# Softmax denominators by column groups, with the low-rank logits and the attended halves moved

## The diff under test

There are four parts. (1) The denominators: before, each of eight 128 x 128 pieces of `p_sum` was the stationary operand and `ones` of 8 columns streamed; after, a 128 x 32 block of ones is the stationary operand in one of four column groups, and 256 columns of `p_sum` stream through each. `p_sum` holds only the first seven tiles, and the eighth, still in `prob[1]`, streams as a second accumulated term. VectorE copies the 128 x 256 result to SBUF (`den_wide`), TensorE transposes it in two 128 x 128 pieces, and the reciprocal reads from there. (2) The attended halves are issued in the order 1, 0, and only half 0 waits for the second `kwT` half; the `c_in` transposes wait for both halves of `x3` and stand before the new transposes. (3) In the low-rank stage, the logits' addition and maximum stand after the first `bn_stats` of the first layer norm instead of after its whole statistics; `low` is multiplied by the unnormalised exponentials, 1/sum is applied in the output's addition, and the constant LORA in the prepared weights. (4) ScalarE, not VectorE, evicts the second half of the first turned `xn_1`.

```diff
-        ones = sb("ones", [P, T])
+        ones = sb("ones", [P, 32])
...
                         elif kind == "low":
-                            last = nc.vector.tensor_copy(lowT[:, 4 * i:4 * i + 4, 0:HR],
-                                                         s[:, :].rearrange("p (t e) -> p t e", t=4))
+                            last = nc.vector.tensor_scalar(lowT[:, 4 * i:4 * i + 4, 0:HR],
+                                                           s[:, :].rearrange("p (t e) -> p t e", t=4), LORA, None, ALU.mult)
...
+        den_wide = xnT[:, 0:2, :].rearrange("p t c -> p (t c)")
...
-        low = sb("low", [P, HR])
+        low = attn
...
+                        act.wait_ge(xnT_done[1], nth(2, c, 2))
+                        nc.scalar.activation(tile4(xnT, 1), shared[1][:, :], ACT.Identity).then_inc(xnT_b_ready[1], 1)
...
-                            act.wait_ge(p_summed, nth(7, a, (-1, 0, 1)[s] if s < 3 else s - 2))
+                            act.wait_ge(p_summed, nth(6, a, (0, 0, 1)[s] if s < 3 else s - 2))
...
-                def statistics(steps, i, b, src):
+                def statistics_first(i, b, src):
 
                     dve.wait_ge(shift_ready[i], nth(1, b - 1, 1))
                     nc.vector.bn_stats(stat[i][:, 0:6], src[:, half(0)])
+
+                def statistics_rest(steps, i, src):
+
                     steps.chain(dve, nc.vector.bn_stats(stat[i][:, 6:12], src[:, half(1)]))
                     nc.vector.memset(var_eps[i][:, :], EPS)
                     steps.chain(dve, nc.vector.bn_aggr(mean_var[i][:, :], stat[i][:, :]))
                     nc.vector.tensor_scalar(neg_mean[i][:, :], mean_var[i][:, 0:1], -1.0, None, ALU.mult)
                     nc.vector.tensor_tensor(var_eps[i][:, :], mean_var[i][:, 1:2], var_eps[i][:, :], ALU.add).then_inc(var_ready[i], 1)
 
+                def statistics(steps, i, b, src):
+                    statistics_first(i, b, src)
+                    statistics_rest(steps, i, src)
+
                 def row_maximum(a, t):
 
...
+                def denominators_inverse(a):
+                    dve.wait_ge(den_cols_done, nth(1, a, 1))
+                    dve.wait_ge(den_turned, nth(2, a - 1, 2))
+                    nc.vector.reciprocal(den_inv[:, :].rearrange("p (g j) -> p g j", j=2),
+                                         scores[1][:, half(1)][:, 0:2 * P].rearrange("p (j g r) -> p g j r", j=2, g=4)[:, :, :, 0]
+                                         ).then_inc(den_inv_ready, 1)
+
...
-                    if chain:
-                        dve.wait_ge(low_done, nth(1, c - 1, 1))
-                        transposed_half(1, c)
...
-                            if s >= 2:
-                                dve.wait_ge(p_summed, nth(7, a, s - 1))
+                            if 2 <= s < T - 1:
+                                dve.wait_ge(p_summed, nth(6, a, s - 1))
                                 nc.vector.tensor_tensor(p_sum[:, :], p_sum[:, :], prob[s % 2][:, :], ALU.add).then_inc(p_summed, 1)
                         if chain and s == 0:
                             half_of_x2(c, 0)
...
                             dve_chain.chain(dve, nc.vector.reciprocal(r_inv[1][:, :], r_sum[1][:, :]))
                     if chain:
 
-                        for h in range(2):
-                            dve.wait_ge(att_done, nth(2, c, h + 1))
+                        for h in (1, 0):
+                            dve.wait_ge(att_done, nth(2, c, 2 - h))
                             nc.vector.scalar_tensor_tensor(res[:, half(h)], shared[h][:, :], r_inv[1][:, :], res[:, half(h)],
                                                            ALU.mult, ALU.add).then_inc(x3_ready, 1)
                     if chain:
...
                         statistics(dve_chain, 3, c, res)
                     if attend:
                         dve.wait_ge(den_done, nth(1, a, 1))
-                        dve.wait_ge(den_turned, nth(2, a - 1, 2))
-                        nc.vector.reciprocal(den_inv[:, :], scores[1][:, 0:T * T].rearrange("p (t e) -> p t e", t=T)[:, :, 0]
-                                             ).then_inc(den_inv_ready, 1)
+                        nc.vector.tensor_copy(den_wide, scores[1][:, 0:2 * P]).then_inc(den_wide_ready, 1)
                     if prepare:
                         for h in range(2):
+                            if attend and h == 1:
+                                denominators_inverse(a)
                             dve.wait_ge(q_hi_ready, nth(2, b, h + 1))
                             nc.vector.scalar_tensor_tensor(q_hl[DQK:P, half(h)], scores[0][0:DQK, half(h)], bqk_col[0:DQK, :],
                                                            q_hl[0:DQK, half(h)].bitcast(F32), ALU.add,
                                                            ALU.subtract).then_inc(q_ready, 1)
+                    if attend and not prepare:
+                        denominators_inverse(a)
+                    if prepare:
                         for h in range(2):
                             dve.wait_ge(cT_hi_ready, nth(2, b, h + 1))
                             nc.vector.tensor_tensor(tile4(cT_lo, h), shared[h][:, :], tile4(cT_hi, h).bitcast(F32),
...
                         x1_half(a, 1)
                     if attend:
                         dve.wait_ge(x1_ready, nth(2, a, 2))
-                        statistics(dve_attend, 1, a, x1)
-                        dve_attend.end()
+                        statistics_first(1, a, x1)
                     if chain:
 
                         dve.wait_ge(low_done, nth(1, c, 1))
                         dve_chain.chain(dve, nc.vector.tensor_tensor(logit[:, :], shared[0][:, HR:HR + E], br_rows[:, :], ALU.add))
                         nc.vector.tensor_reduce(r_max[2][:, :], logit[:, :], AX_X, ALU.max, negate=True).then_inc(l_max_ready, 1)
+                    if attend:
+                        statistics_rest(dve_attend, 1, x1)
+                        dve_attend.end()
+                    if chain:
                         dve.wait_ge(l_exp_ready, nth(1, c, 1))
-                        dve_chain.chain(dve, nc.vector.reciprocal(r_inv[2][:, :], r_sum[2][:, :]))
-                        dve_chain.chain(dve, nc.vector.tensor_scalar(route1[:, :], r_exp[1][:, :], r_inv[2][:, :], LORA, ALU.mult, ALU.mult))
                         dve.wait_ge(lowT_done, nth(1, c - 1, 1))
                         nc.vector.tensor_tensor(low[:, :].rearrange("p (h r) -> p h r", h=E),
                                                 shared[0][:, 0:HR].rearrange("p (h r) -> p h r", h=E),
-                                                route1[:, :].unsqueeze(2).to_broadcast([P, E, R]), ALU.mult).then_inc(low_ready, 1)
+                                                r_exp[1][:, :].unsqueeze(2).to_broadcast([P, E, R]), ALU.mult).then_inc(low_ready, 1)
+                        nc.vector.reciprocal(r_inv[2][:, :], r_sum[2][:, :]).then_inc(lora_scale_ready, 1)
                     if prepare:
                         key_remainder(b, 0)
                     if chain:
...
                                                     ALU.subtract).then_inc(v_ready, 1)
                     if chain:
                         dve.wait_ge(stored, nth(16, c - 1, 16))
+                        dve.wait_ge(lora_scale_ready, nth(1, c, 1))
                         for h in range(2):
                             dve.wait_ge(out_done, nth(2, c, h + 1))
-                            nc.vector.tensor_tensor(result[:, half(h)], shared[h][:, :], res[:, half(h)], ALU.add).then_inc(out_ready, 1)
+                            nc.vector.scalar_tensor_tensor(result[:, half(h)], shared[h][:, :], r_inv[2][:, :], res[:, half(h)],
+                                                           ALU.mult, ALU.add).then_inc(out_ready, 1)
                         dve_chain.end()
 
                 iterations(dve, body)
...
                             transposes(0, kw, kwT_done)
                         if chain and s == 7:
                             pe.wait_ge(attnT_ready, nth(1, c, 1))
+                            pe.wait_ge(val_loaded, nth(16, c, 16))
+                            mm(shared[1][:, :], attnT[:, :], c_val[:, half(1)], start=True, stop=True).then_inc(att_done, 1)
                             pe.wait_ge(kwT_ready, nth(2, a, 2))
-                            pe.wait_ge(val_loaded, nth(16, c, 16))
-                            for h in range(2):
-                                mm(shared[h][:, :], attnT[:, :], c_val[:, half(h)], start=True, stop=True).then_inc(att_done, 1)
+                            mm(shared[0][:, :], attnT[:, :], c_val[:, half(0)], start=True, stop=True).then_inc(att_done, 1)
                         if prepare and s == 7:
                             pe.wait_ge(c_loaded, nth(16, b, 16))
                             pe.wait_ge(exp_ready, nth(8, a, 7))
...
```

(23 more changed lines are left out.)

## The computation

```python
def L0_xattn(xn, init):            # xn: 128 x 1024, init: the context, 128 x 1024
    q = einsum('dc,bct->btd', Wq, init) + bq          # 1024 x 64
    k = einsum('dc,bct->bdt', Wk, init) + bk[None, :, None]
    attention = softmax(einsum('btd,bds->bts', q, k)) # 1024 x 1024
    v = einsum('oc,bct->bto', Wv, xn) + bv
    return einsum('bts,bsc->bct', attention, v)
def L0_ffn(xf):                    # 8 experts' scales, sign weights
    routing = softmax(xf @ gate_w.T)
    return xf * (routing @ in_channel_scale) @ sign(weight).T * (routing @ out_channel_scale) + bias
def L1_xattn(text, features):      # 128 x 1024 each
    Q, K = text @ Wq.T + bq, features @ Wk.T + bk
    return softmax(Q @ K.T / sqrt(1024)) @ features
def L1_ffn(x):                     # 8 heads of rank 16, SCALING = 2
    scores = 8 * softmax(x @ Wr.T + br)
    return SCALING * einsum('bshr,hor,bsh->bso', einsum('bsd,hrd->bshr', x, A), B, scores)
x = x + L0_xattn(layernorm(x), ctx); x = x + L0_ffn(layernorm(x))
x = x + L1_xattn(layernorm(x), ctx); x = x + L1_ffn(layernorm(x))
```

## The kernel as it stood

| what | value |
|---|---|
| median of three runs | 2289.28 us (2288.61 to 2291.84) |
| profiled execution, its own time | 2289.61 us |
| span of that execution | 2287.8 us |
| mean granted TensorE clock | 0.978 |
| PE (TensorE matmul) busy | 2156.8 us, 94% |
| DVE (VectorE) busy | 1894.8 us, 83% |
| ACT (ScalarE) busy | 1115.3 us, 49% |
| POOL (GpSimd) busy | 261.0 us, 11% |
| chain that ended last | PE 67%, DVE 13%, issue 8%, ACT 4% |

### Its profile

How to read it: one execution, slowest core, us unless ns; L and a number is a source line. 1 busy time by engine, 2 the same in 40 slices (tenths; PEclk the granted TensorE clock), 3 DMA queues, 4 the chain that set the end, 5 groups by cost and what they waited for, 6 DMA issues and landing times.

```text
span 2287.8 us, 35728 instructions
## 1 busy us (share of the span) xinstructions
PE 2156.8 (94%) x11422; PEld 1709.7 (75%) x11422; DVE 1894.8 (83%) x3170; ACT 1115.3 (49%) x1657; POOL 261.0 (11%) x302
## 2 busy tenths in 40 slices
PE   0996999999999999999999999999999999999986
PEld 0784777777777777777777777777777777777774
DVE  1435898989898889988988888998898888899873
ACT  1102555555555555555555555555555555555541
POOL 0000011111111111111111111111111111111100
PEclk7998999999999999999999999999999999999996
DMA  8015343333333333323333333433333333333300
GB/s 245 28 47 165 102 130 111 95 104 112 120 120 127 128 110 128 111 98 101 112 120 120 126 128 110 128 110 98 102 111 120 122 125 128 110 128 111 99 20 28
DMA packets 126250, 254.03 MB, mean 111 GB/s; under 512 B 23248, under 2 KB 31696, under 8 KB 126224
## 3 DMA queue, kind: packets, MB, share of 16 engines
q1 hardware_dynamic: 114656, 251.71, 33.8%
q10 hardware_dynamic: 11568, 1.98, 0.6%
HBM read 215.89 MB, written 20.97 MB: 104 GB/s over the span
## 4 chain that ended last, share of the span: by engine, by line
PE 67%; DVE 13%; issue 8%; ACT 4%; DVEq 0%; SPq 0%; POOL 0%; ACTq 0%; POOLq 0%
PE acc L1110 14%; PE shared L1084 5%; PE shared L1085 5%; PE scores L1099 5%; PE scores L1098 5%; PE shared L1039 5%; PE scores L1059 4%; PE acc L1070 3%; PE acc L1073 3%; PE acc L1071 3%; PE shared L1201 3%; PE shared L1185 3%; PE scores L1212 2%; PE scores L1206 2%; DVE neg_max L820 2%
## 5 line engine op out<-in xcount | busy, mean ns | idle before, releaser
L927 DVE TENSOR_TENSOR p_lo<-prob,p_hi 128x1024 fp32r<-128x1024 f32 x256 | 312.5, 1221 | 103.4 <-ACT p_hi L738 85.7
L731 ACT ACTIVATE prob<-scores 128x1024 f32<-128x1024 f32 x256 | 260.5, 1017 | 241.2 <-PE scores L1099 190.1
L646 POOL TENSOR_TENSOR rstd<-var_eps,minus_half 128x1 f32<-128x1 f32 x128 | 126.9, 991 | 1840.3 <-DVE var_eps L814 1840.3
L820 DVE TENSOR_REDUCE neg_max<-scores 128x1 f32<-128x1024 f32 x256 | 309.3, 1220 | 33.1 <-PE scores L1059 31.6
L738 ACT ACTIVATE p_hi<-prob 128x1024 fp32r<-128x1024 f32 x256 | 271.3, 1060 | 42.8 <-PE acc L1110 38.6
L935 DVE TENSOR_TENSOR p_sum<-p_sum,prob 128x1024 f32<-128x1024 f32 x192 | 234.0, 1219 | 0.0
L1070 PE MATMUL acc<-m_hi,cT_hi 128*128 128x512 f32 x512 | 217.9, 426 | 3.6 <-DVE cT_lo L980 2.7
L1084 PE MATMUL shared<-signT,y_hi 128*128 128x512 f32 x512 | 206.7, 404 | 0.4 <-ACT oscale L720 0.4
L1098 PE MATMUL scores<-q_hl,k_hh 128*128 128x512 f32 x512 | 201.4, 393 | 1.8 <-DVE q_m L909 1.4
L1085 PE MATMUL shared<-signT,y_lo 128*128 128x512 f32 x512 | 202.3, 395 | 0.0
L1073 PE MATMUL acc<-m_ring,cT_hi 128*128 128x512 f32 x512 | 202.1, 395 | 0.0
(11 more groups left out here) (219 smaller groups left out, 4245.1 us busy)
## 6 DMA issues: line engine op xcount, KB each, us to landing
m_ring<-m_low SPq DMA_DIRECT2D x512, 256.0 KB, 3.1
c_in<-in_ctx SPq DMA_DIRECT2D x32, 512.0 KB, 3.3
xn<-in_x SPq DMA_DIRECT2D x32, 512.0 KB, 4.1
x<-in_x SPq DMA_DIRECT2D x32, 512.0 KB, 3.3
c_val<-in_ctx SPq DMA_DIRECT2D x32, 512.0 KB, 3.8
out_x<-oscale SPq DMA_DIRECT2D x32, 512.0 KB, 3.0
q_m<-q_hl SPq DMA_DIRECT2D x32, 256.0 KB, 3.1
k_hh<-k_hh SPq DMA_DIRECT2D x32, 256.0 KB, 3.4
```

Of the source, the lines that this page charges most:

```text
L731: nc.scalar.activation(prob[s % 2][:, :], scores[s % 2][:, :], ACT.Exp).then_inc(exp_ready, 1)
L820: nc.vector.tensor_reduce(neg_max[:, t:t + 1], scores[t % 2][:, :], AX_X, ALU.max, negate=True).then_inc(row_max, 1)
L927: nc.vector.tensor_tensor(p_lo[s % 2][:, :], prob[s % 2][:, :], p_hi[s % 2][:, :].bitcast(F32), ALU.subtract).then_inc(p_lo_ready, 1)
```

## Forecast, written ahead of the run

The prediction took TensorE to bound the kernel. It summed 2289 - 15 (`low`) - 5.5 (`kwT`) - 21 (denominators) + 8 (transposes) = 2256 us, and allowed 4 us for new waits: 2260 us, range 2249 to 2274 us.

## Measured

The edit saved 1.8% of the run time.

| what | before | after |
|---|---|---|
| median of four runs each | 2288.95 us (2287.9 to 2291.84) | 2248.42 us (2246.97 to 2251.36) |
| ratio of the times, 95% interval | | 0.9823 [0.9806, 0.9840] |
| profiled execution, span | 2287.8 us | 2245.2 us |
| PE busy | 2156.8 us | 2135.0 us |
| DVE busy | 1894.8 us | 1851.9 us |

The kernel became 40.5 us faster. The pass is read from two successive transposes of `low` (L1248 before, L1280 after) in the middle of the span; the granted clock is 1.00 there before and after, so the clock does not make the difference of a pass.

A forecast was written before the change was run, and what follows sets the result against it.

The forecast's parts named there:

- new waits: At the copy or the output sum: waits of 0.1 us or so, for which 4 us were allowed in all.
- TensorE bounds the kernel where the change acts: Whole loop: TensorE 94% busy, 63.5 us a batch; VectorE, 83% busy, mostly behind it.
- The wait for `low` is worth 15 us, that for `kwT` 5.5 us: TensorE's waits for VectorE: `low` about 0.5 us sooner clears 0.4 us, 15 us in all; one attended half clears 5.5 us.
- The denominators' matmuls save 0.65 us: Denominators on TensorE: 1.85 us per batch becomes 1.1 to 1.3 us, about 0.65 us less, 21 us in all.
- the way in which the time would have ended near 2337 us: Denominators: column groups fail to overlap at 256 columns, 16 passes take 3.8 us, 1.9 us more per batch; slower overall: 0.07.
- The two transposes cost 0.26 us and the copy has 0.3 us of slack: After the denominators: two added transposes cost 8 us in all; VectorE's wide copy ends during 1.07 us of `c_in` transposes.
- another such wait: At the output sum, a slower form on VectorE: a possible new wait of 0.1 us or so, within the 4 us allowed.
- The addition dropped from VectorE buys little by itself: VectorE's running sum for the denominators: dropping its 1.22 us buys little by itself, as VectorE is mostly behind TensorE.

## Review

### Why the prediction was too small

The forecast was 2260 us, from 2289 less 15 us for a cleared wait on `low`, 5.5 us for a cleared wait on `kwT` and 21 us for faster denominator matmuls, plus 8 us for two transposes and 4 us for new waits. Measured were 2248.4 us against 2288.95 us, 40.5 us less. The main cause of that gain is that TensorE, which bounds the pass, got through one 18.5 us stretch of it (from the transpose of the second attention's `attn` to that of `low`) 1.21 us sooner, in each of the 30 full passes of the loop (36 us): 0.58 us at the wait for `low`, 0.43 us at the attended halves and the `kwT` wait in front of them, and a net 0.2 us at the denominators, with the costs of the second term, the copy and the transposes counted in. The remaining 4 us lie in the setup and the first and last passes, and were not assigned. A part of them may be the clock: between 100 and 200 us from the start, in the setup, the granted clock was 0.88 in the profiled execution before and 0.91 in the one after.

Beside the forecast's terms, the rows times 30 give 17 us for `low` (forecast 15), 13 us for `kwT` (5.5), 21 us for the denominators' matmuls (21) and 15 us of costs around them (8 + 4), 0.51 us a pass, of which 0.04 us lie behind the last value tile. The term that was mis-sized most is the one for `kwT`.

**TensorE bounds the kernel where the change acts.** Right. Outside the stretch the pass took 45.06 us before and 45.07 us after, and with the 0.68 us eviction given back to VectorE the kernel took 2249.7 us, the same.

**The wait for `low` is worth 15 us, that for `kwT` 5.5 us.** This is the step that failed: the mechanism was right, the size was read off the wait rows. With the low-rank stage alone put back (logits behind the whole statistics, reciprocal and scaling in front of `low`) the kernel lost 18.0 us; with the attended halves alone put back it lost 14.2 us, although the wait row came back with only 5.6 us. The reason is in the matmuls' records. In a stream of 512-column matmuls of the high and low parts a record is 0.39 to 0.40 us long but the next one starts 0.23 us after it, as these rows of the product before `low` show, from TensorE's timeline of the kernel before (start us, length us):

```profile
1018.67 0.40 PE L1073 MATMUL acc<-m_ring,cT_hi 128*128 128x512 f32 x1
1018.91 0.40 PE L1070 MATMUL acc<-m_hi,cT_hi 128*128 128x512 f32 x1
1019.15 0.39 PE L1071 MATMUL acc<-m_hi,cT_lo 128*128 128x512 f32 x1
1019.38 0.40 PE L1073 MATMUL acc<-m_ring,cT_hi 128*128 128x512 f32 x1
1020.18 0.33 PE L1248 MATMUL shared<-ident,low 128*128 128x128 f32 x1 [0.41 <-DVE low L1003]
```

The idle of 0.41 us is counted from the modelled end of the last record, 1019.78. Had nothing been waited for, the transpose would have started 0.23 us after 1019.38, at about 1019.61, so the wait cost about 0.57 us; the traces before and after differ there by 0.58 us. For `kwT` the row says 0.20 us, the start moved by 0.35 us, and the query and key products behind it by 0.43 us: the four matmuls that had waited took 1.82 us to the next work, and 1.72 us when nothing was waited for. The Trainium skill, page "TensorE: Matmul & The Clock Gate", section "Step-by-step: what each phase is for", says that the drain of one matmul overlaps the fill of the next; these rows agree, with a length of 0.40 us beside a spacing of 0.23 us. The Trainium skill, page "Perfetto Trace Analysis", section "Tensor Engine Instruction (MATMUL, LD_WEIGHTS)", says that the end of a matmul in the trace is computed and not observed; no run here can show that, but it is a reason to take starts and not ends.

**The denominators' matmuls save 0.65 us.** Right: 1.71 us from their start to the next work became 1.00 us, 0.71 us less, of which 0.10 us went to a longer way from the query and key products to them (1.81 against 1.71 us). Four column groups do overlap at 256 columns, so the way in which the time would have ended near 2337 us, with 3.8 us for the 16 passes, did not occur.

**The two transposes cost 0.26 us and the copy has 0.3 us of slack.** The first is about right, as such transposes start 0.11 us apart (eight of them take 0.87 us to the next work, 1056.15 to 1057.02), but there was no slack. VectorE's copy of the wide sums ends at 1054.42 us, and TensorE's next transpose starts at 1054.47 us, 0.18 us after the last one of `c_in`, as these rows of the two timelines after the change show:

```profile
1054.00 0.42 DVE L985 COPY xnT<-scores 128x256 f32<-128x256 f32 x1
...
1054.29 0.27 PE L1062 MATMUL shared<-ident,c_in 128*128 128x128 f32 x1
1054.47 0.33 PE L1247 MATMUL scores<-ident,xnT 128*128 128x128 f32 x1
```

The way from the first `c_in` transpose to the last value tile grew by 0.37 us (0.82 to 1.19 us). With 0.10 us more between the query and key products and the denominators, the costs of the new form were 0.47 us and not 0.26 us. Over 30 passes that is 6 us more than the transposes alone, against 4 us allowed for new waits. At the output sum, where the forecast saw another such wait, none came: outside the stretch the pass did not change.

**The addition dropped from VectorE buys little by itself.** Wrong for this form, and an addition of work shows it best: with a reduction of 1.21 us put where the eighth addition was, and nothing else changed, the kernel took 2279.2 us, 30.8 us more. With the column groups kept and all eight tiles added by VectorE, the kernel took 2279.4 us: half the passes on TensorE, and 31.0 us slower than the changed kernel. The wide copy stands behind VectorE's residual and statistics, and an addition of 1.22 us in front of them makes TensorE wait 1.06 us for the copy. With part 1 undone as a whole (old matmuls, eighth addition back) the kernel took 2269.4 us, 20.9 us more, of which some 9 us (0.31 us a pass at TensorE) are a wait of ScalarE's normalisation for late statistics; that the addition makes them late is read from the timeline.

The three undone parts lose 18.0, 14.2 and 20.9 us, 53 us together and not 40.5 us. The parts overlap. The normalisation's wait appears only with the attended halves sooner and the eighth addition on VectorE; the kernel before has no such wait, and its `kwT` wait makes the query and key products, and ScalarE's work behind them, 0.43 us later; that this hides the other wait is read from the timelines. The same sizes read in the other order: the parts other than the denominators won 19.2 us by themselves (2288.5 us for the kernel before, run beside it, to 2269.36 us), and the denominators 20.9 us on top.

### What to carry to other kernels

Size a wait of TensorE by starts, not by the idle in its row: take the start after the wait, less the start of the last matmul before it, less the spacing of the same matmuls when nothing is waited for. Here this gave 0.57 of the 0.58 us at `low` and 0.35 of the 0.43 us at `kwT`, where the wait rows showed 0.41 and 0.20 us. A form that puts a copy on another engine between two matmuls needs that engine's position at that moment, not its busy share: walk its timeline up to the copy, and count what the change takes out in front of it as part of the form. When several parts clear waits on one path, undo each alone, and do not expect the losses to add to the gain: here they were 53 us against 40.5 us.

### What the runs showed of the hardware

- Eight float32 passes of 256 columns in four column groups took 0.45 us from their start to the start of the next eight (1052.47 to 1052.92), 0.056 us a pass, while the gate's sixteen passes of 128 columns took 0.57 us to the start of the next work (1090.59 to 1091.16, in the kernel before). Going into the column groups cost 0.10 us (1.81 us against 1.71 us for the same products when 128-column-wide stationaries follow), and about as much coming out (1.00 us against twice 0.45 us). The Trainium skill, page "TensorEngine Tiling (Array Packing)", section "Key Properties", says that changing the tiling mode drains TensorE; the trace agrees, with 0.1 us at each change.
- VectorE's copy of 128 x 256 float32 from PSUM took 0.42 us, and a reduction of 128 x 1024 in SBUF to one column 1.21 us, as long as the addition in whose place it stood (1.22 us).
- Four plain float32 records of 512 columns took 1.82 us from their start to the next work when they had waited for `kwT` (1067.77 to 1069.59), and 1.72 us when they had waited for nothing (1048.94 to 1050.66): 0.1 us on top of the wait itself.
